# First convolution of the inverted block issued between the span matmuls, two buffers for the top features, and a new staging of the normalised image

## The edit

Conv1 is no longer issued as bursts of its own. In each burst of spans, 48 tiles of 32 x 32 in three rounds of 16, the first turn of conv1 (rows 0 to 63 of the array) is issued beside the first half-round of spans, and the second turn (rows 64 to 127) beside the last. The places for conv2's taps and layer 2's pairs become three a step. The top features `ft` have two buffers. n is staged in the ring `near_t`, whose borders are zero already, and its pieces are stored in the order in which the loads need them; the loads wait piece by piece. The buffer `hs` goes, and `yt` is one of its own. The last two pairs of layer 2's first pass and the limits move behind the first conv1 of the next image, with their small results in bank 5.

```diff
-PARTS = 4
+PARTS = 3
+N_ORDER = (3, 4, 5, 7, 0, 1, 2, 6)
...
-        hs = sb("hs", [P, 2 * BLOCK * PAD])
-        ft = sb("ft", [P, GROUPS, 2, PAD])
+        ft = [sb(f"ft{k}", [P, GROUPS, 2, PAD]) for k in range(2)]
...
-        n_stage = hs[:, :].rearrange("p (a b w) -> p a b w", a=N_SLOTS, w=PAD)
-        yt = hs[:, 0:512 * Y_SLOTS].rearrange("p (a w) -> p a w", w=512)
+        n_stage = near_t[:, :, :].rearrange("p (a b) w -> p a b w", a=N_SLOTS)
+        yt = sb("yt", [P, Y_SLOTS, 512])
...
             def load_r(i, d):
...
                 for half in (1, 0):
+                    if d < 2:
+                        for j in ((range(3, 6), range(0, 3))[half] if d == 0 else range(6, N_PARTS)):
+                            pool.wait_ge(n_stored[j % N_SLOTS], landed_n(i, j))
...
             def features(t, i, n):
-                for k in range(N_SLOTS):
-                    pool.wait_ge(n_stored[k], landed_n(i, N_PARTS - N_SLOTS + k))
                 load_r(i, 0)
...
-            def spans(i, d, part):
+            def spans_conv1(i, d, part):
+                half = 1 - part
+                if d > 0:
+                    spans_ready(i, d - 1, part)
+                for turn in range(4):
+                    first_turn, last_turn = turn == 0 and d < STEPS, turn == 3 and d < STEPS
+                    if first_turn:
+                        conv1_ready(i, d, half, 0)
+                    if last_turn:
+                        conv1_ready(i, d, half, 1)
+                    for c in range(GROUPS):
+                        for a in range(2):
+                            if first_turn:
+                                conv1(i, d, half, 0, a, c)
+                            if turn > 0 and d > 0:
+                                span(i, d - 1, part, turn - 1, a, c)
+                            if turn < 3 and d > 0:
+                                span(i, d - 1, part, turn, 2 + a, c)
+                            if last_turn:
+                                conv1(i, d, half, 1, a, c)
...
             def features(t, i, n):
-                if t is not None:
-                    pe.wait_ge(coef2_ready, t + 1)
                 for d in range(STEPS + 1):
-                    if d > 0:
-                        spans(i, d - 1, 0)
-                    if d < STEPS:
-                        conv1(i, d, 1, 0)
+                    spans_conv1(i, d, 0)
+                    if t is not None and d == 0:
+                        limits(t)
...
                     second(t, i, d, 0)
-                    if d < STEPS:
-                        conv1(i, d, 1, 1)
...
+                    spans_conv1(i, d, 1)
...
                     second(t, i, d, 1)
-                    if d > 0:
-                        spans(i, d - 1, 1)
-                    if d < STEPS:
-                        conv1(i, d, 0, 0)
...
                     if d < STEPS:
                         reduce(i, d)
-                        conv1(i, d, 0, 1)
-                    second(t, i, d, 3)
+                    second(t, i, d, 2)
+
+            def limits(t):
+                layer2(t, PAIRS - 2, 0)
+                layer2(t, PAIRS - 1, 0)
+                pe.wait_ge(ext_ready, t + 1)
...
+                pe.wait_ge(coef2_ready, t + 1)
...
             def y_evicted(t, k):
                 if k == 0:
                     act.wait_ge(coef2_ready, t + 1)
-                    for j in range(N_SLOTS):
-                        act.wait_ge(n_stored[j], landed_n(min(t + 1, IMAGES - 1), N_PARTS - N_SLOTS + j))
```

More of the change, by code:

```diff
@@ L89, in build @@
         qt = sb("qt", [P, GROUPS, 2, SIDE])
-        n_stage = hs[:, :].rearrange("p (a b w) -> p a b w", a=N_SLOTS, w=PAD)
-        yt = hs[:, 0:512 * Y_SLOTS].rearrange("p (a w) -> p a w", w=512)
-        junk = [hs[:, SIDE * k:SIDE * (k + 1)] for k in range(16)]
+        n_stage = near_t[:, :, :].rearrange("p (a b) w -> p a b w", a=N_SLOTS)
+        yt = sb("yt", [P, Y_SLOTS, 512])
+        junk = [yt[:, k // 2, SIDE * (k % 2):SIDE * (k % 2 + 1)] for k in range(2 * Y_SLOTS)]
         w0 = sb("w0", [P, 6, 32])
@@ L138, in build @@
         psum = ctx.enter_context(nc.psum_tensor("psum", [P, 8, 512], f32))
-        small_h, small_t, small_y = psum[:, 1, :], psum[:, 0, :], psum[:, 3, 256:]
+        small_h, small_t, small_l, small_y = psum[:, 1, :], psum[:, 0, :], psum[:, 5, :], psum[:, 3, 256:]
         consts_in, borders_in, const_made = sem("consts_in"), sem("borders_in"), sem("const_made")
@@ L168, in build @@
         out_made = [sem("out_top_made"), sem("out_bottom_made")]
-        MADE = 6
+        MADE = 7
         OUT_DMAS, R_DMAS = 33, 4
@@ L192, in loaded, with landed_n @@
             return 16 * R_DMAS * sum(len(windows(v % STEPS)) for v in range(t % 2, t + 1, 2))
[L194 to L198, removed]
+        def landed_n(img, j):
+            dmas = [sum(len(n_parts(k, p)) for p in range(4)) for k in N_ORDER]
+            place = range(j % N_SLOTS, N_PARTS, N_SLOTS)
+            return 16 * (img * sum(dmas[m] for m in place) + sum(dmas[m] for m in place if m <= j))
         def n_parts(k, p):
@@ L239, in y_pairs @@
         def y_pairs(d, part):
-            return range(8 * d + 2 * part, 8 * d + 2 * part + 2) if d < 2 else ()
+            return range(8 * d + (0, 2, 5)[part], 8 * d + (2, 5, 8)[part]) if d < 2 else ()
         block = ctx.enter_context(nc.Block())
@@ L292, in middle @@
                 if n is not None:
-                    for k in range(N_PARTS):
-                        sp.wait_ge(n_made, n * (N_PARTS + N_SLOTS) + (2 * k + 2 if k < N_SLOTS else N_SLOTS + k + 1))
+                    for j, k in enumerate(N_ORDER):
+                        sp.wait_ge(n_made, n * N_PARTS + j + 1)
                         for p in range(4):
@@ L298, in middle @@
                                 sp.dma_start(bass.AP(dst.tensor, dst.offset, [[PAD, lanes], [2 * ROW_N, chunks], [1, PAD]]),
-                                             n_stage[32 * p + lane:32 * p + lane + lanes, k % N_SLOTS, b:b + chunks, :]
-                                             ).then_inc(n_stored[k % N_SLOTS], 16)
+                                             n_stage[32 * p + lane:32 * p + lane + lanes, j % N_SLOTS, b:b + chunks, :]
+                                             ).then_inc(n_stored[j % N_SLOTS], 16)
             def late(t):
@@ L314, in _ @@
         def _(pool):
-            fills = [(zero[:, :], 0.0), (expo[:, :], -0.5), (euler[:, :], EULER), (ft[:, :, :, :], 0.0),
+            fills = [(zero[:, :], 0.0), (expo[:, :], -0.5), (euler[:, :], EULER), (ft[0][:, :, :, :], 0.0), (ft[1][:, :, :, :], 0.0),
                      (near_t[:, :, :], 0.0), (near_b[:, :, :], 0.0)]
@@ L396, in group_stats, with conv1_ready @@
                 last.then_inc(group_ready[k], 1)
-            def conv1(i, d, half, turn):
+            def conv1_ready(i, d, half, turn):
                 t = i * STEPS + d
@@ L403, in conv1 @@
                 need(pe, fb_made, 2 * t + (2 if half == 0 else turn))
+            def conv1(i, d, half, turn, a, g):
+                t = i * STEPS + d
                 n = len(windows(d))
                 kind = 0 if half == 0 else n == 1 and 2 or 1
[L406 to L411, removed]
+                row = 32 * (2 * turn + a)
+                done = nc.tensor.matmul(psum[32 * g:32 * g + 32, a, 0:SIDE * n], w1[row:row + 30, kind, :],
+                                        rt[row:row + 30, 2 * (t % 2):2 * (t % 2) + n, half, g * PAD:g * PAD + SIDE], start=True, stop=True)
+                if (a, g) == (1, GROUPS - 1):
+                    done.then_inc(f_summed, 1)
             def reduce(i, d):
@@ L422, in reduce, with spans_ready @@
                 last.then_inc(q_summed, 1)
-            def spans(i, d, part):
+            def spans_ready(i, d, part):
                 t = i * STEPS + d
@@ L430, in spans, with span @@
                     pe.wait_ge(ab_mult, t + 1)
+            def span(i, d, part, dx, g, c):
+                t = i * STEPS + d
                 n = len(windows(d))
-                for dx in range(3):
-                    for c in range(GROUPS):
[L434 to L437, removed]
+                done = nc.tensor.matmul(psum[32 * c:32 * c + 32, 4 + g, 0:SIDE * n], wab[32 * g:32 * g + 32, int(n == 1), part, dx, :],
+                                        ft[t % 2][32 * g:32 * g + 32, c, 0:n, dx:dx + SIDE], start=(dx == 0), stop=(dx == 2))
+                if (dx, g, c) == (2, 1, GROUPS - 1):
+                    done.then_inc(ab_summed, 1)
+            def spans_conv1(i, d, part):
[8 more added lines that the diff above has]
+                        conv1_ready(i, d, half, 1)
+                    for c in range(GROUPS):
+                        for a in range(2):
[7 more added lines that the diff above has]
+                                conv1(i, d, half, 1, a, c)
             def conv2(i, u, k):
@@ L488, in tail_bias @@
                 pe.wait_ge(wl_ready, (t + 1) * 2)
```

(80 more changed lines are left out.)

## What the kernel has to compute

```python
x = x + _L0_conv_ref(_gn(x), L0_conv_weight)        # circular 3x3 convolution
x = x + _L1_conv_ref(_gn(x), W1, b1, Wred, ...)     # see below
x = x + _L2_conv_ref(_gn(x), w, b)                  # 1x1, leaky ReLU, (y - min) / (max - min)
x = x + _L3_conv_ref(_gn(x))                        # halves gated by dot products of sums

def _L1_conv_ref(x, W1, b1, Wred, bred, Wspan, bspan, W2, b2, Weca):
    xs = x.reshape(B * C, 1, H, W)
    f = mish(conv2d(xs, W1, b1))                    # conv1: 4 features per channel
    top, bot = (f[:, :, :H2], f[:, :, H2:])
    ker = conv2d(jax.nn.relu(conv2d(bot, Wred, bred)), Wspan, bspan)
    ...
    top_inv = (patches * ker[:, None]).sum(axis=2)  # 3x3 patches of top
    ...
    shuffled = jnp.concatenate([ti, jnp.roll(bo, -1, axis=1)], axis=3).reshape(B, 4 * C, H, W)
    out = mish(conv2d(shuffled, W2, b2))            # conv2
    pooled = out.mean(axis=(2, 3))
    ...
    return x * gate[:, :, None, None]
```

## Baseline

| | |
|---|---|
| time, median of 3 runs | 5485.02 us (5471.89 to 5491.66) |
| profiled execution: time, span | 5480.58 us, 5478.8 us |
| TensorE matmul busy | 4713.4 us (86%) |
| VectorE, ScalarE, GpSimd busy | 45%, 38%, 46% |
| mean granted clock of TensorE | 0.923 |
| chain that ended last | TensorE 60%, GpSimd 12%, ScalarE 10%, VectorE 9% |
| TensorE idle before conv1 (L409) on an unseen release ("issue") | 115.3 us, 17 times |
| TensorE idle before conv1 on ScalarE's eviction of `fb` | 113.4 us, 98 times |

### Its profile

One profiled execution on the slowest core, in us unless ns is written; L12 is line 12 of the kernel. 1 busy time (PEld: TensorE's weight loads), 2 busy tenths in 40 slices (PEclk: granted clock), 3 DMA queues, 4 the chain that ended last, 5 costly groups with the idle time before them and its releaser, 6 DMA issues.

```text
span 5478.8 us, 174440 instructions
## 1 busy us (share of the span) xinstructions
PE 4713.4 (86%) x78352; PEld 1770.9 (32%) x78352; DVE 2480.6 (45%) x4434; ACT 2060.8 (38%) x2529; POOL 2529.9 (46%) x4106
## 2 busy tenths in 40 slices
PE   3988979899798997989989898897988979899894
PEld 1332323333233332333323333332333323333231
DVE  1236263452634526354363534626345273543725
ACT  2334344342433424343343433434334243433432
POOL 3517445173551726526164460735517265361741
PEclk8998989989899998999999899898999989999996
DMA  4636647365473645737367473664736557373651
GB/s 116 176 103 171 191 110 202 100 172 164 126 209 100 181 134 141 210 94 201 103 173 196 105 204 101 170 173 122 209 100 180 139 146 210 94 199 100 172 168 34
DMA packets 592615, 821.64 MB, mean 150 GB/s; under 512 B 146752, under 2 KB 477312, under 8 KB 591872
## 3 DMA queue, kind: packets, MB, share of 16 engines
q0 software_dynamic: 222720, 471.08, 31.7%
q1 hardware_dynamic: 369152, 339.40, 22.0%
HBM read 400.40 MB, written 134.78 MB: 98 GB/s over the span
## 4 chain that ended last, share of the span: by engine, by line
PE 60%; POOL 12%; ACT 10%; DVE 9%; issue 4%; SPq 3%; DMA 2%; POOLq 0%; ACTq 0%; DVEq 0%
PE psum L459 22%; PE psum L435 15%; PE psum L409 9%; PE psum L564 8%; POOL rt L333 6%; POOL acc L352 4%; PE psum L420 3%; ACT qt L646 3%; ACT xt L694 2%; SPq L298 2%; PE psum L573 2%; ACT fb L638 2%; DVE xt L889 2%; ACT ft L627 1%; POOL near_b L345 1%
## 5 line engine op out<-in xcount | busy, mean ns | idle before, releaser
L333 POOL DMA_DIRECT2D rt<-normalised x2688 | 1517.7, 573 | 394.3 <-DMA normalised<-hs 342.3
L459 PE MATMUL psum<-near_t,w 128*32 128x512 f32 x5760 | 1512.4, 627 | 53.4 <-issue 51.4
L459 PE MATMUL psum<-near_b,w 128*32 128x512 f32 x5664 | 1516.3, 629 | 0.0
L409 PE MATMUL psum<-rt,w 30*32 30x512 f32 x11264 | 1011.7, 601 | 258.9 <-issue 115.3
L435 PE MATMUL psum<-ft,wab 32*32 32x512 f32 x33792 | 1179.0, 587 | 43.8 <-ACT ft L627 29.7
L345 POOL DMA_DIRECT2D near_b<-fb x1056 | 579.9, 567 | 1303.4 <-PE psum L459 1104.5
L799 DVE TENSOR_TENSOR ti<-psum,qt 128x2048 f32<-128x2048 f32 (+1 forms) x176 | 385.5, 2190 | 1015.7 <-PE psum L435 907.5
L638 ACT ACTIVATE fb<-psum,bcol 128x1024 f32<-128x1024 f32 (+1 forms) x352 | 378.2, 1074 | 1108.9 <-PE psum L409 1108.9
L802 DVE TENSOR_TENSOR ti<-psum,ti 128x2048 f32<-128x2048 f32 (+1 forms) x176 | 386.0, 2193 | 903.9 <-PE psum L435 800.6
L435 PEld LDWEIGHTS psum<-ft,wab 32*32 32x32 f32 x33792 | 497.8, 104 | 729.9 <-issue 449.2
L627 ACT ACTIVATE ft<-psum,bcol 128x1024 f32<-128x1024 f32 (+1 forms) x352 | 377.4, 1072 | 833.7 <-PE psum L409 833.7
(11 more groups left out here) (123 smaller groups left out, 4040.0 us busy)
## 6 DMA issues: line engine op xcount, KB each, us to landing
rt<-normalised POOLq DMA_DIRECT2D x2688, 120.7 KB
near_b<-fb POOLq DMA_DIRECT2D x1056, 128.0 KB
near_t<-ti SPq DMA_DIRECT2D x1040, 128.0 KB
xt<-x_dram SPq DMA_DIRECT2D x512, 128.0 KB
normalised<-hs SPq DMA_DIRECT2D x496, 129.0 KB, 2.6
out_dram<-xt SPq DMA_DIRECT2D x496, 128.0 KB, 4.4
out_dram<-xt SPq DMA_DIRECT2D x16, 112.0 KB, 4.3
normalised<-hs SPq DMA_DIRECT2D x16, 96.8 KB, 2.3
```

The lines of the kernel that those rows point to most:

```text
L333: pool.dma_start(rt[32 * g:32 * g + 30, 2 * (t % 2) + s % 2, half, 0:GROUPS * PAD - 2], bass.AP(src.tensor, src.offset, [[ROW_N, 10], [1, ...
L409: last = nc.tensor.matmul(psum[32 * g:32 * g + 32, a, 0:SIDE * n], w1[row:row + 30, kind, :], rt[row:row + 30, 2 * (t % 2):2 * (t % 2) + n ...
L459: last = nc.tensor.matmul(bank[rows:rows + 32, :], w2[:, kind, tap, :], ring[:, at:at + 2, dx:dx + SIDE], start=(k == 0), stop=(k == TAPS ...
```

## Measured

New time over old: 1.0148, so slower.

The changed kernel takes 5568.32 us (median of 4, 5555.43 to 5571.23) against 5487.44 us before in the same comparison: ratio 1.0148, 95% interval 1.0122 to 1.0174. It is 1.5% slower. The profiled execution spans 5564.3 us.

What follows compares the result with a forecast made beforehand. TensorE was taken to bound an image's later steps, VectorE the first ones. Steps 3 to 10 (12.4 us), step 11 and earlier loads summed to 16.4 us x 16 images = 262 us saved: 5250 us, range 5140 to 5400.

Steps and rivals of the forecast that it cites:

- early loads: Between images: twelve stores, not all 34, release the bottom loads, some 11 us earlier.
- the gain in steps 3 to 10: Shorter woven bursts save 2.2 us in each of four two-unit steps and 0.9 in each of four one-unit steps: 12.4 us an image.
- loss in step 11: Step 11 of each image was forecast to lose 0.5 us.
- the time between images: From one image to the next: bottom loads start some 11 us earlier, layer 2's second pass only about 4.5 us earlier.
- The size of the burst: Spans woven with conv1: 64 tiles make four full rounds, about 4.3 us with the drain, for both turns.
- the first steps: Steps where layer 2's outputs pass through VectorE, which sets the pace; shorter bursts bring little there.
- two-unit steps: Four of steps 3 to 10: 1.0 us gained in the first half, 1.2 in the second.
- one-unit steps: Four of steps 3 to 10: first half goes from 6.8 to about 7.2 us awaiting VectorE's product; second half gains 1.3.
- way to the other side: Each burst stalls on ScalarE's eviction, each second on VectorE, transfers fall behind: 1 us more per burst, 5560 us; slower 0.08.

## Looking back

### Why the prediction was wrong

Forecast were 5250 us, 16.4 us less an image; measured were 5568.32 us, 6.3 us more.

**Main cause of the measured outcome: the limits of layer 2 (its minimum and maximum) now wait behind the loads of the next image.** The forecast had layer 2's second pass start 4.5 us earlier; it starts 4.3 us later after the start of layer 0 (86.35 us against 82.06). The early loads were forecast well: the bottom loads start 8.7 us behind the first store instead of 19.6, and with the new staging of the normalised image alone the kernel took 5394.6 us, 89 us less than before. What failed was the step "the limits follow the first conv1, so layer 2's second pass starts only about 4.5 us earlier". It left out how long the chain behind the conv1 is: two turns with an eviction between them, two pairs, VectorE's extremes, two small matmuls with a wait each, 13.8 us in all, while TensorE idled 4.4 us in front of the load. With the last two pairs and the limits alone put back in front of the conv1, the kernel took 5438.95 us, 129 us less than the changed kernel and 0.8% less than before.

**The larger miss against the forecast: the gain in steps 3 to 10, 12.4 us an image, did not come.** Of the 262 us forecast, 190 were to come from the weave (conv1 issued between the span matmuls), less its loss in step 11, and 72 from the time between images. Measured were 44 us lost by the weave, and 40 lost between images (89 won by the staging, 129 lost by the limits).

The size of the burst was right: 4.39 us with both turns of conv1, 4.3 forecast. So was the remark that little would come of it in the first steps: from layer 0 to step 3 an image takes 144.8 us with the weave and the limits in their old place, and 144.9 us without the weave. With the limits in their old place and only 9/16 of the bytes of x loaded, steps 5 to 8 won 5.7 us by the weave, where 6.2 were forecast. That the sum fits is in part luck: the two-unit steps won 3.1 us of 4.4, the one-unit steps 2.6 where 1.8 were forecast, though TensorE waits about 2.4 us for VectorE's product in each of them. Steps 3 to 10 together won 3.2 us of the 12.4 in that comparison: step 3 lost 0.1 us, step 4 1.6 and step 9 1.1, and step 10 won 0.3. Two things were missed.

First, the transfers. The forecast opened with a TensorE that works back to back in the later steps, and spoke of transfers only as the way to the other side ("transfers fall behind"). From step 5 to the stall at step 9 the DMA engines are 81 to 92% busy in the changed kernel, and from step 6 to that place 81 to 93% in the kernel before. At step 9 the copies of `ti`, VectorE's product, stand behind the loads of x, VectorE waits for them before it may write `ti` again, and TensorE waited 12.55 us there in one image. With only 9/16 of the bytes of x loaded (the rest left out), step 9 falls from 29.5 to 20.4 us in the changed kernel, and from 24.5 to 19.6 us in the kernel before; the gap between the two kernels falls from 81 to 2 us. With all of x loaded, TensorE comes from step 3 to step 9 in 3.5 us less than before, and step 9 is 5.0 us longer. The Trainium skill, page "DMA: Bandwidth & Descriptors", section "Issuing engines are not separate DMA queues", says that transfers issued from different engines end up on the same 16 DMA engines and interleave there. The trace agrees as far as it goes: over step 8 and the beginning of step 9 the DMA engines are 87% busy, 51% with the queue of GpSimd's transfers and 35% with that of the sync engine's. How much of the delay is the place in the queue and how much the load of the engines no run told apart.

Second, VectorE is not free at every step. The forecast gave each two-unit step 2.2 us; step 4 lost 1.6 us instead (limits in the old place, lighter loads). Timeline of VectorE and TensorE at step 4 of the changed kernel, to the start of conv2 behind the second burst:

```profile
2219.29 5.30 DVE L947 TENSOR_SCALAR xt<-xt,osc,obi 128x256 f32<-128x256 f32 x16
2224.52 2.27 DVE L816 TENSOR_TENSOR ti<-psum,qt 128x2048 f32<-128x2048 f32 x1
...
2226.84 1.05 PE L411 MATMUL psum<-rt,w 30*32 30x512 f32 x1 [2.87 <-DVE ti L816]
...
2232.53 0.62 PE L485 MATMUL psum<-near_t,w 128*32 128x512 f32 x2
```

Layer 3 of the previous image (L947) stands in front of the product on VectorE, and TensorE, which had a turn of conv1 and one more place to fill this time before, waits 2.9 us. The wait costs more than itself here: the burst behind it takes 5.69 us (2226.84 to 2232.53) instead of 4.39, with records of 1.05 us instead of 0.58 to 0.61, and the granted clock from there to the end of the step is 0.90. A wait of 2.47 us at step 3 was followed by no such loss, and no run changes the clock or the order on VectorE alone, so this second part is read from the trace and not shown by an experiment. Waits of this kind, step 9 and step 11 (where nothing is left between the bursts) are what the traces show of why the weave, with the transfers lightened and the limits in the old place, is worth 21 us (5313.43 against 5334.38) and not some 190. With all of x loaded, the weave with its three places costs 44 us (5438.95 against 5394.6). That it loses more at step 9 (6.9 us) than it won before (4.8) is not explained by any run.

**The strongest way to the other side was named with 5560 us, and the time is 5568 us.** That they agree is luck. The 5560 stood for 1 us more in each burst (320 bursts on top of 5250 us would give 5570). Its first part, a stall on ScalarE's eviction in each burst, did not happen: waits for `fb` fell from 113.4 to 21.7 us. Its other two, VectorE and the transfers, did, but not once a burst: the 503.5 us on VectorE are 111 waits of very different length, the largest of them through a transfer. The late limits, which cost most, were not in it. The chances given to a time that is not less, 13% together, were too small.

Staging -89 us, weave +44 and limits +129 make +84, and measured were +81. They are the steps of one chain of kernels, so this sum must come out and is no proof of the parts; in another order each step may have another size, and with lighter loads the weave's has the other sign.

### What to carry to other kernels

When work is moved behind a load, what follows that work inherits the whole of the load's wait; short chains that others depend on are better laid into the time of the load than behind it. Before bursts on one engine are shortened, read the DMA share of the same stretch: here it stood at 81 to 93%, and TensorE only arrived earlier at a wait for a transfer. And where the second of two bursts needs a result that another engine makes from the first, work that stood between the bursts hid that engine's time (2.19 us here). If this work is merged into the bursts, subtract from the gain what the first engine must now wait.

### What the runs showed of the hardware

TensorE's busy time says nothing here of which kernel is faster: it is 4713 us before, 4495 us in the slower changed kernel, and 4749 us with the new staging alone, which is faster than both.

The idle times around the moved limits also show in the granted clock. Windows of the changed kernel over the limits and behind them:

```profile
2116.00:2130.00 14.00, 7.86 (x39) 2.23 (x39) 5.14 (x24) 2.23 (x2) 12.72 (x23) 0.62 0.87 236
2130.00:2137.20 7.20, 5.85 (x36) 1.58 (x36) 3.72 (x5) 2.67 (x3) 3.24 (x5) 0.72 0.30 74
```

TensorE is busy for 7.86 of 14.00 us, the granted clock means 0.62 there, close to the lower of its two levels (1.2 of 2.4 GHz), and the two pairs at 2130.05 take 3.78 us. At this place the loss is not the change's alone: with the limits put back, the same pairs take 3.73 us. Over the whole execution, though, the granted clock is 0.923 before, 0.901 in the changed kernel and 0.914 with the limits put back. An estimate from these traces, TensorE's busy time multiplied by the share of the clock not granted in it, gives 268, 338 and 286 us lost to the clock. So as much as some 50 of the 129 us that the move of the limits costs may be a slower TensorE behind the waits; no run told the two apart.
